# Small tables ahead of the big weights, in a ring of three buffers

### What does this kernel compute?

```python
e = jnp.stack([tbl_0[ids[:, 0]], ..., tbl_25[ids[:, 25]]], axis=1)      # 512 x 26 x 128, float32
combined = jnp.concatenate((dense_features[:, None, :], e), axis=1)     # 512 x 27 x 128
interactions = jnp.einsum('bfd,bgd->bfg', combined, combined)
iu, ju = jnp.triu_indices(27, k=1)                                      # 351 pairs
z = jnp.concatenate((dense_features, interactions[:, iu, ju]), axis=1)
h = jnp.concatenate([z, dense_features], axis=1)                        # 512 x 607
h = jnp.maximum(h @ W_top1 + b_top1, 0.0)                               # 512
h = jnp.maximum(h @ W_top2 + b_top2, 0.0)                               # 256
y = h @ W_top3                                                          # 512 x 1
```

### Which lines change?

The table loads go ahead of `w1_dense`, `w1_back` and `w2_sb` on the queue, into three buffers; the ids follow their table, in a ring of four; the split parts keep two buffers. The order of `STEPS` is new. `h1_T` and `h2_T` become rings of two tiles. The chunk counts are now taken per table; all eight tables still have 8 chunks of 125 rows.

```diff
+TABLE_BUFS, SPLIT_BUFS, ID_BUFS = 3, 2, 4
-        hot_ids = sb("hot_ids", [P, NHOT, B], I32)
+        hot_ids = sb("hot_ids", [P, ID_BUFS, B], I32)
-        table_sb = sb("table_sb", [HP, 2, HC, D])
+        table_sb = sb("table_sb", [HP, TABLE_BUFS, HC, D])
...
-        STEPS = [("rows",), ("hot", 0), ("dense",), ("hot", 1)]
-        STEPS += group(0, 0) + [("hot", 2)] + group(0, 1) + [("hot", 3)] + group(0, 2) + [("hot", 4)]
-        STEPS += group(0, 3) + [("hot", 5)] + group(0, 4) + group(1, 0) + [("hot", 6)]
-        STEPS += [("hot", 7)] + group(1, 1) + group(1, 2)
-        STEPS += pairs(0, group(1, 3), [], group(1, 4))
-        STEPS += pairs(1, layer1(0, "dense"), group(2, 0)) + layer1(0, *range(WIDE)) + group(2, 1)
-        STEPS += layer1(0, "packed") + group(2, 2) + [("layer2", 0)] + layer1(1, "dense", *range(WIDE)) + group(2, 3)
-        STEPS += [("layer3", 0)] + layer1(1, "packed") + group(2, 4) + [("layer2", 1)]
-        STEPS += pairs(2, group(3, 0)) + [("layer3", 1)] + layer1(2, "dense") + group(3, 1)
-        STEPS += layer1(2, 0) + group(3, 2) + layer1(2, 1)
-        STEPS += pairs(EARLY, [], layer1(2, 2)) + layer1(2, "packed") + group(3, 3)
-        STEPS += group(3, 4) + [("layer2", 2)]
-        STEPS += pairs(LATE, [], layer1(3, "dense")) + [("layer3", 2)]
-        STEPS += layer1(3, "packed", *range(WIDE)) + [("layer2", 3), ("layer3", 3)]
+        STEPS = [("rows",), ("hot", 0), ("dense",)] + group(0, 0) + [("hot", 1)] + group(0, 1) + [("hot", 2)]
+        STEPS += group(0, 2) + [("hot", 3)] + group(0, 3) + group(0, 4) + [("hot", 4)] + group(1, 0) + [("hot", 5)]
+        STEPS += group(1, 1) + [("hot", 6)] + group(1, 2) + [("hot", 7)] + group(1, 3)
+        STEPS += pairs(0, [], group(1, 4)) + layer1(0, "dense", *range(WIDE)) + group(2, 0) + layer1(0, "packed")
+        STEPS += pairs(1, [("layer2", 0)], group(2, 1)) + layer1(1, "dense", *range(WIDE)) + [("layer3", 0)]
+        STEPS += group(2, 2) + layer1(1, "packed") + group(2, 3) + [("layer2", 1)] + group(2, 4)
+        STEPS += pairs(2, [("layer3", 1)], group(3, 0)) + layer1(2, "dense", *range(WIDE)) + group(3, 1)
+        STEPS += layer1(2, "packed") + group(3, 2) + [("layer2", 2)]
+        STEPS += pairs(EARLY, [("layer3", 2)]) + layer1(3, "dense") + group(3, 3) + layer1(3, "packed") + group(3, 4)
+        STEPS += pairs(LATE) + layer1(3, *range(WIDE)) + [("layer2", 3), ("layer3", 3)]
...
             def load_table(h):
-                sp.dma_start(hot_ids[:, h, :], ids_T[HOT[h] - 1, :].partition_broadcast(P)).then_inc(s_hot_ids[h], 16)
-                if h >= 2:
-                    sp.wait_ge(s_lo, h - 1)
+                if h >= TABLE_BUFS:
+                    sp.wait_ge(s_lo, h - TABLE_BUFS + 1)
...
+                if h >= ID_BUFS:
+                    sp.wait_ge(s_onehot, compared[h - ID_BUFS + 1])
+                    sp.wait_ge(s_onehot_tail, h - ID_BUFS + 1)
+                sp.dma_start(hot_ids[:, h % ID_BUFS, :],
+                             ids_T[HOT[h] - 1, :].partition_broadcast(P)).then_inc(s_hot_ids[h], 16)
...
             load_table(0)
+            load_table(1)
...
             sp.dma_start(dense_sb[:, :, :], dense.rearrange("(t p) d -> p t d", p=P)).then_inc(s_dense, 16)
-            load_table(1)
             load_table(2)
+            load_table(3)
+            load_table(4)
             sp.dma_start(w1_dense[:, :], w_top1[0:D, :]).then_inc(s_w1_ends, 16)
             sp.dma_start(w1_back[:, :], w_top1[D + PAIRS:2 * D + PAIRS, :]).then_inc(s_w1_ends, 16)
+            load_table(5)
             sp.dma_start(w2_sb[:, :, :], w_top2.rearrange("(c p) n -> p c n", p=P)).then_inc(s_w2, 16)
             sp.wait_ge(s_w1_zeroed, 2)
-            for h in range(3, NHOT):
+            for h in range(6, NHOT):
                 load_table(h)
-                for f in range((h - 3) * COLS // (NHOT - 3), (h - 2) * COLS // (NHOT - 3)):
+                for f in range((h - 6) * COLS // (NHOT - 6), (h - 5) * COLS // (NHOT - 6)):
                     load_w1_pairs(f)
```

More of the change, by code:

```diff
@@ L75, in dlrm_tower @@
     place = {s: i for i, s in enumerate(fetched)}
[L76 to L79, removed]
+    HP = 125
+    hot_chunks = [tables[s - 1].shape[0] // HP for s in HOT]
+    HC = max(hot_chunks)
+    SIZES = sorted(set(hot_chunks))
+    chunks_before = [sum(hot_chunks[:h]) for h in range(NHOT + 1)]
+    compares = [[range(c, c + 1) for c in range(n - 1)] for n in hot_chunks]
     MOST = HP // 16 * 16
     assert D == P and B == BANK and w_top1.shape[0] == 2 * D + PAIRS
-    assert all(tables[s - 1].shape[0] == hot_rows == HC * HP for s in HOT)
+    assert all(tables[s - 1].shape[0] == n * HP for s, n in zip(HOT, hot_chunks))
     assert sorted(HOT + fetched) == list(range(1, NF))
@@ L99, in dlrm_tower @@
         ids_sb = sb("ids_sb", [P, TILES, NT], I32)
-        hot_ids = sb("hot_ids", [P, NHOT, B], I32)
-        row_number_int = sb("row_number_int", [HP, HC], I32)
-        row_number = sb("row_number", [HP, HC])
-        minus_row = sb("minus_row", [HP, 1])
+        hot_ids = sb("hot_ids", [P, ID_BUFS, B], I32)
+        row_number_int = sb("row_number_int", [HP, len(SIZES), HC], I32)
+        row_number = sb("row_number", [HP, len(SIZES), HC])
+        minus_row = sb("minus_row", [HP, len(SIZES)])
         one_col = sb("one_col", [HP, 1])
-        table_sb = sb("table_sb", [HP, 2, HC, D])
-        table_hi = sb("table_hi", [HP, 2, HC, D], F32R)
-        table_lo = sb("table_lo", [HP, 2, HC, D], F32R)
+        table_sb = sb("table_sb", [HP, TABLE_BUFS, HC, D])
+        table_hi = sb("table_hi", [HP, SPLIT_BUFS, HC, D], F32R)
+        table_lo = sb("table_lo", [HP, SPLIT_BUFS, HC, D], F32R)
         onehot = sb("onehot", [HP, HC, B], F32R)
@@ L122, in dlrm_tower @@
         w2_sb = sb("w2_sb", [P, C1, H2])
-        h1_T = sb("h1_T", [P, C1, B])
-        h2_T = sb("h2_T", [P, C2, B])
+        h1_T = sb("h1_T", [P, C1, 2, P])
+        h2_T = sb("h2_T", [P, C2, 2, P])
         y_sb = sb("y_sb", [1, B])
@@ L279, in h1_sum, with compared_to @@
             return mlp_ps[:, c // 2, c % 2 * P:(c % 2 + 1) * P]
+        compared = [sum(hot_chunks[:h]) - h for h in range(NHOT + 1)]
+        def compared_to(h, c):
+            before = 0
+            for chunks in compares[h]:
+                before += len(chunks)
+                if c in chunks:
+                    return compared[h] + before
         block = ctx.enter_context(nc.Block())
@@ L285, in load_table @@
             def load_table(h):
-                sp.dma_start(hot_ids[:, h, :], ids_T[HOT[h] - 1, :].partition_broadcast(P)).then_inc(s_hot_ids[h], 16)
-                if h >= 2:
-                    sp.wait_ge(s_lo, h - 1)
-                rows = tables[HOT[h] - 1].rearrange("(p c) d -> p c d", c=HC)
-                sp.dma_start(table_sb[0:MOST, h % 2, :, :], rows[0:MOST]).then_inc(s_table[h], 16)
-                sp.dma_start(table_sb[MOST:HP, h % 2, :, :], rows[MOST:HP]).then_inc(s_table[h], 16)
+                n = hot_chunks[h]
+                rows = tables[HOT[h] - 1].rearrange("(p c) d -> p c d", c=n)
+                if h >= TABLE_BUFS:
+                    sp.wait_ge(s_lo, h - TABLE_BUFS + 1)
+                sp.dma_start(table_sb[0:MOST, h % TABLE_BUFS, 0:n, :], rows[0:MOST]).then_inc(s_table[h], 16)
+                sp.dma_start(table_sb[MOST:HP, h % TABLE_BUFS, 0:n, :], rows[MOST:HP]).then_inc(s_table[h], 16)
+                if h >= ID_BUFS:
[3 more added lines that the diff above has]
+                             ids_T[HOT[h] - 1, :].partition_broadcast(P)).then_inc(s_hot_ids[h], 16)
             def load_w1_pairs(f):
@@ L340, in _ @@
             nc.gpsimd.memset(ident[:, :], 0.0).then_inc(s_ident_zero, 1)
-            nc.gpsimd.iota(row_number_int[:, :], pattern=[[1, HC]], base=0,
-                           channel_multiplier=HC).then_inc(s_row_number_int, 1)
+            for i, n in enumerate(SIZES):
+                nc.gpsimd.iota(row_number_int[:, i, :], pattern=[[1, HC]], base=0,
+                               channel_multiplier=n).then_inc(s_row_number_int, 1)
             pool.wait_ge(s_ident_zero, 1)
@@ L377, in split_table @@
                 act.wait_ge(s_table[h], 32)
-                if h >= 2:
-                    act.wait_ge(s_onehot_used, HC * (h - 1))
-                copy(table_hi[:, h % 2, :, :], table_sb[:, h % 2, :, :]).then_inc(s_hi, 1)
+                if h >= SPLIT_BUFS:
+                    act.wait_ge(s_onehot_used, chunks_before[h - SPLIT_BUFS + 1])
+                n = hot_chunks[h]
+                copy(table_hi[:, h % SPLIT_BUFS, 0:n, :], table_sb[:, h % TABLE_BUFS, 0:n, :]).then_inc(s_hi, 1)
             def move_hot(h):
-                act.wait_ge(s_onehot_used, HC * (h + 1))
+                act.wait_ge(s_onehot_used, chunks_before[h + 1])
                 copy(features_T[:, :, HOT[h]], mlp_ps[:, h % 2, :]).then_inc(s_hot_moved, 1)
@@ L397, in relu_h1 @@
                 act.wait_ge(s_h1, C1 * t + C1 // 2)
```

(54 more changed lines are left out.)

### Where does the old version spend its time?

One profiled execution on the slowest core, in us unless ns is written; L12 is line 12 of the kernel. 1 busy time (PEld: TensorE's weight loads), 2 busy tenths in 40 slices (PEclk: granted clock), 3 DMA queues, 4 the chain that ended last, 5 costly groups with the idle time before them and its releaser, 6 DMA issues.

```text
span 166.7 us, 2748 instructions
## 1 busy us (share of the span) xinstructions
PE 104.8 (63%) x1085; PEld 88.1 (53%) x1085; DVE 59.3 (36%) x163; ACT 74.9 (45%) x155; POOL 77.5 (47%) x79
## 2 busy tenths in 40 slices
PE   0068884994399982222210101399999998989985
PEld 0056752783378862111100000199988987979883
DVE  6362973780787600000000005054520254451610
ACT  8154729780979851000000004074852488464621
POOL 4777877787878777777777772000000000000000
PEclk9999999689879997555555555559999999999999
DMA  3999999996331121121121120002120002002000
GB/s 64 242 248 247 334 225 232 235 241 185 114 119 47 33 66 48 47 63 47 47 62 48 47 63 31 0 4 64 31 64 1 0 4 67 15 4 72 12 0 0
DMA packets 9811, 14.47 MB, mean 87 GB/s; under 512 B 2439, under 2 KB 6015, under 8 KB 9799
## 3 DMA queue, kind: packets, MB, share of 16 engines
q1 hardware_dynamic: 7495, 9.59, 22.9%
q0 software_dynamic: 2304, 4.72, 10.5%
HBM read 13.25 MB, written 1.05 MB: 86 GB/s over the span
## 4 chain that ended last, share of the span: by engine, by line
PE 57%; issue 29%; DVE 6%; ACT 4%; DMA 3%; SPq 0%; DVEq 0%; ACTq 0%
PE mlp_ps L549 21%; PE dots_ps L582 16%; PE mlp_ps L618 10%; PE mlp_ps L632 5%; PE turn_ps L560 5%; DVE pairs_T L264 4%; DMA hot_ids<-in_ids_T_dram 3%; DVE onehot L469 2%; ACT h_T L398 1%; ACT pairs_T L358 1%; ACT features_T L358 1%; PE turn_ps L641 1%; ACT onehot L417 0%; ACT onehot L419 0%; SPq L305 0%
## 5 line engine op out<-in xcount | busy, mean ns | idle before, releaser
L350 POOL DMA_INDIRECT gathered<-in_tbl_dram,ids_sb x72 | 76.7, 1065 | 23.4 <-issue 21.6
L582 PE MATMUL dots_ps<-features_T 128*64 128x52 f32 x640 | 28.7, 234 | 35.6 <-issue 35.5
L582 PEld LDWEIGHTS dots_ps<-features_T 128*64 128x64 f32 x640 | 25.1, 149 | 37.6 <-issue 36.7
L264 DVE COPY pairs_T<-dots_ps 32x112 f32<-32x112 f32 (+3 forms) x80 | 19.6, 245 | 65.7 <-remote 44.9
L358 ACT ACTIVATE pairs_T<-dots_ps 32x112 f32<-32x112 f32 (+3 forms) x80 | 18.8, 235 | 48.4 <-remote 37.2
L549 PE MATMUL mlp_ps<-onehot,table_hi 125*128 125x512 f32 x64 | 28.5, 467 | 11.9 <-issue 8.7
L358 ACT ACTIVATE features_T<-turn_ps 128x512 f32<-128x512 f32 (+1 forms) x21 | 20.7, 1016 | 16.1 <-PE turn_ps L560 13.0
L549 PE MATMUL mlp_ps<-onehot,table_lo 125*128 125x512 f32 x64 | 26.0, 424 | 0.0
L469 DVE TENSOR_SCALAR onehot<-hot_ids,row_number 125x512 fp32r<-125x512 int32 x56 | 23.4, 485 | 3.7 <-DMA hot_ids<-in_ids_T_dram 2.7
L549 PEld LDWEIGHTS mlp_ps<-onehot,table_hi 125*128 125x128 f32 x64 | 14.1, 223 | 17.0 <-issue 10.2
L476 DVE TENSOR_TENSOR table_lo<-table_sb,table_hi 125x1024 fp32r<-125x1024 f32 x8 | 9.9, 1234 | 15.8 <-issue 15.8
(11 more groups left out here) (32 smaller groups left out, 45.2 us busy)
## 6 DMA issues: line engine op xcount, KB each, us to landing
table_sb<-in_tbl_dram SPq DMA_DIRECT2D x8, 448.0 KB
hot_ids<-in_ids_T_dram SPq DMA_DIRECT2D x8, 256.0 KB
gathered<-in_tbl_dram,ids_sb POOLq DMA_INDIRECT x72
spread_dram<-pairs_T SPq DMA_DIRECT2D x4, 256.0 KB, 2.5
w_sb<-in_W_top_dram SPq DMA_DIRECT2D x1, 512.0 KB
table_sb<-in_tbl_dram SPq DMA_DIRECT2D x8, 52.0 KB
dense_sb<-in_r_dense_features_dram SPq DMA_DIRECT2D x1, 256.0 KB
w_dense<-in_W_top_dram SPq DMA_DIRECT2D x1, 256.0 KB
```

Of the source, the lines that this page charges most:

```text
L264: last = copy(pairs_T[SLOTS * f0:SLOTS * (f0 + 1), chunks.start:end, b0:b0 + 2 * n_samples - 1:2], src.rearrange("p b f -> p f b"))
L350: nc.gpsimd.indirect_dma_start(gathered[:, t, place[s], :], None, tables[s - 1], bass.IndirectOffsetOnAxis(ap=ids_sb[:, t, s - 1:s], axis= ...
L582: last = nc.tensor.matmul(dots_view(p, half)[2 * SLOTS * g:2 * SLOTS * (g + 1), place, :, 0:COLS], x.rearrange("p w s -> p (w s)"), x[:, : ...
```

### What were the times without the change?

| | before |
|---|---|
| median of 3 runs (lowest, highest) | 178.09 us (168.53, 180.89) |
| profiled execution: its own time, its span | 168.53 us, 166.7 us |
| TensorE matmul busy | 104.8 us (63%) |
| GpSimd busy | 77.5 us (47%) |
| ScalarE, VectorE busy | 74.9 us, 59.3 us |
| chain that ended last | PE 57%, issue 29%, DVE 6%, ACT 4%, DMA 3% |

### What was predicted before the run?

The prediction took the gathers, 72 in one row on one engine, to hold the crawl until about 107 us, with dense TensorE work after; -1 for the crawl and +4.5 -1.1 -2 for the tail made about zero: 176 us, range 160 to 187.

### Did it help?

New time over old: 1.2111, so slower.

| | before | after |
|---|---|---|
| median of 12 runs each (lowest, highest) | 174.54 us (168.53, 184.58) | 211.01 us (203.80, 221.51) |
| profiled execution: its own time, its span | 168.53 us, 166.7 us | 205.52 us, 203.7 us |
| TensorE matmul busy | 104.8 us (63%) | 111.8 us (55%) |
| GpSimd busy | 77.5 us (47%) | 74.6 us (37%) |
| ScalarE, VectorE busy | 74.9 us, 59.3 us | 75.3 us, 60.6 us |

The changed kernel is slower: the ratio is 1.2111, with a 95% interval of 1.2037 to 1.2184. Executions of one kernel lie up to 10% apart here, in a fast and a slow state: the ratio is that of the fast ones (169.1 and 204.8 us on average), medians and ranges are of all, and where a stretch is read, single profiled executions are compared.

A forecast was written before the change was run, and what follows sets the result against it.

The forecast's parts named there:

- the crawl: From about 62 to 107 us TensorE issues one instruction at a time until the gathers end; absorbs almost all early gain, -1 us.
- the sum of the tail: From 107 us to the end, dense TensorE work of some 59 us: changed waits were summed as +4.5 -1.1 -2 us.
- the new wait in the last tile: Packed chunk close behind the early pairs: copies, store and reload about 7 us against some 2.5 us of work, about 4.5 us.
- 1.1 us of the packed chunk at the end: In the last tile, the packed chunk's 1.1 us leaves the end of the kernel, counted as -1.1 us.
- 2 us of other waits: In the tail from 107 us on, about 2 us of TensorE's other waits were to go, counted as -2 us.
- the way to slower: Every tile waits for its packed chunk by 2 to 4 us, nothing given back: 186 us; slower by over 2% had 0.30.
- early gain: In the lookups up to about 58 us, three table buffers and earlier loads end the last lookup some 6 us sooner, almost all absorbed.
- gap of 4.96 us: TensorE's longest gap among the lookups, at 39.37 us, read as ahead of lookup five with its table not split yet.

### Why was the prediction wrong?

The prediction was 176 us, within 160 to 187, with its chances spread almost evenly (faster 0.36, within 2% 0.34, slower 0.30); the median was 211.01 us, and the ratio 1.21.

**The main cause is the place of the packed chunk in the new order.** A tile's packed chunk needs its pairs copied, stored to DRAM and loaded back. The old order put other work over that trip, mostly the products of the next pairs (in tile 1 the layers of tile 0); the new one asks for the chunk ahead of them, in every tile. With the old order up to the first pairs and the new one behind, the kernel took 208.6 us; with only the wait for the packing taken out of that, 177.2 us (profiled executions: spans of 199.2 and 174.7 us). Of the 37.0 us between the profiled executions of the two kernels (203.7 less 166.7), the steps that were run apart give: 24.5 us for this wait (199.2 less 174.7), 7.8 us for the rest of the new tail, where TensorE waits 7.7 us for copies that it reads next, against 1.1 us in the old tail (174.7 less 166.9, the span with the new loads and the old order), 4.5 us for the new order of the lookups (203.7 less 199.2), and 0.2 us for the new loads and rings with the old order (166.9 less 166.7). These are single executions, and the small shares are rough: by the lowest times the new order of the lookups costs 2.8 us here. The 24.5 us are more than the 16.4 us of waiting: the matmuls, too, were busy 7.5 us longer (64.4 against 56.9 us from the end of the crawl on). The granted clock fell after such idle times, in the changed kernel to 0.50 from 181.6 to 190.0 us, right after its longest wait, and without the waits it was 1.00 from 120 us on.

**The step that failed: the sum of the tail.** It counted the new wait in the last tile alone, 4.5 us, and set against it 3.1 us that would go (1.1 us of the packed chunk at the end, 2 us of other waits). The same order stood in the list for all four tiles. Measured were 14.7 us in four waits: 6.7 us in the last tile, and 8.0 us in the other three, which the sum had at nothing. In the last tile the trip was put at 7 us against 2.5 us of work; it took 8.1 us against 1.4, since the reload, taken to be like the store (2.5 us), took 3.8 us: three issues of 0.6 us one after another, and the landing of the fourth. In the first tile both halves of the copies (16 on ScalarE, with a turned group between them) stand in the row as well, and the trip took 11.4 us. Where 2 us of other waits were to go, TensorE's waits for copies in the tail rose from 1.1 to 8.9 us. And the sum had nothing for the clock. The last link of the trip, a reload of 2 KB, took 1.80 us from its issue, where the store of 256 KB took 2.31 us. The Trainium skill, page "DMA: Bandwidth & Descriptors", section "Anatomy of one DMA — SWDGE (gpsimd) path", puts about 2 us of a DMA of that path down to a fixed cost, mostly the receipt of the write. The reloads here go by SyncE's queue, and their 1.80 us are near that. The sentence on the way to slower named a wait in every tile, but at 2 to 4 us with nothing for the clock: 186 us.

**The early gain was worth nothing, as said, but the new order of the lookups had a cost, which the prediction did not count.** The prediction had the last lookup end 6 us earlier. (The gap of 4.96 us that it read stood ahead of the sixth lookup, not the fifth.) With the new loads alone it ended 3 us earlier (55.1 against 58.1 us) and the time stayed (168.2 us at the lowest, 166.9 us of the kernel before). In the whole change it ended at 111.9 us. Six of the eight lookups were through TensorE by 47.4 us, where the kernel before had six by 49.8 us; but the crawl, the stretch in which TensorE's semaphore counts reach the other engines late, began at some 44 us in place of 62, and in it a chunk of a lookup cost 5.6 us.

**The crawl until the gathers end was seen, but misread.** The prediction took it for a slow TensorE, which costs little as long as TensorE has little to do. But its signals are late as well: products that started at 43.9 to 47.0 us were seen by VectorE and ScalarE at 54.8 to 92.7 us. That held up the handshakes of the lookups that fell into it. That it ends with the gathers was right: without the last 36 of them, full pace came back at 56.7 us, 6 us after the last one was sent, in place of 105 us. With the old tail behind it, the new order of the lookups cost more than the 4.5 us above: 184.4 us (177.9 to 188.4), where the new loads alone took 168.5 us (168.2 to 169.6). In its profiled execution the slow counts began at some 20 us and left three lookups to be done behind them, where the changed kernel had one.

**What stays open.** Why the counts become slow, and what starts it. With the old order of the lookups the begin lay behind them, at 57 to 62 us, in all four kernels (one profiled execution each); with the new order it lay at some 20 to 53 us, in all five. So it goes with the order, but what in the order moves it was not shown. It is not the fetch of TensorE's instructions: with the fetch moved from between 43 and 45 us to between 22 and 24 us the slow counts came at some 40 us again, and the time was 211.2 us; and in two kernels they began ahead of every instruction fetch in the trace.

### What carries over to other kernels?

Where a chunk makes a round trip through DRAM, measure the whole trip from the last product to the landed reload, and see for every pass of the loop, not for the last alone, what work stands between. A wait is not the whole price: look at the granted clock of the stretch behind it. And before a gap on a loading queue is closed, ask what the end hangs on: with the old order of steps, 3 us of earlier lookups were worth nothing, as the gathers went on to 100 us.

### What did the runs show of the hardware?

While GpSimd sent indirect DMAs, TensorE's semaphore counts could fall behind its work by 46 us (a product started at 47.04 us, seen at 92.66 us), at a steady 1.4 us for each of its instructions, although its products had just started every 0.23 us (46.58, 46.81, 47.04 us). With the last gather sent at 50.7 us the delay was gone by 56.7 us, with the last at 97.5 us by 106.6 us.
